# Softcapped attention: mask added ahead of exp, second exp for prob_hi, low parts on VectorE, sums by matmul with a column of ones

### What does this kernel compute?

```python
q = (x @ wq.T)...; k = (x @ wk.T)...; v = (x @ wv.T)...   # x 1024 x 256, 16 query heads, 4 key heads, 128 wide
q = q * rsqrt(mean(q * q, axis=-1) + 1e-6) * q_gamma      # k likewise
attn = einsum('bhtd,bhsd->bhts', q, k) * 128 ** -0.5
attn = 50.0 * tanh(attn / 50.0)
attn = where(causal, -inf, attn)                          # causal: strictly above the diagonal
attn = softmax(attn, axis=-1)
out = einsum('bhts,bhsd->bhtd', attn, v)                  # heads joined, then out @ wo.T
x = layernorm(x + out)
x = layernorm(x + experts(x))                             # 2 shared experts, 32 routed, top 6
```

### What does the change do?

The mask becomes 0 / -30000 and is added by VectorE to the tanh output; ScalarE takes a second exp of the same input straight into prob_hi; VectorE takes over all low parts, that of o from PSUM without the copy o_raw; the transposes with reductions become matmuls against two columns of ones. GpSimd keeps the pow of the inverse RMS. ScalarE's tanh is issued one step ahead, and VectorE's order within a step is new.

```diff
@@ gpsimd
-            nc.gpsimd.memset(causal[:], 1.0)
+            nc.gpsimd.memset(causal[:], 0.0)
+            nc.gpsimd.memset(ones[:], 1.0)
...
             def step(g, n, end):
-                if n < end and STEP_MASKS[n % NSTEP]:
-                    pool.wait_ge(exp_done.sem, exp_done.value(g, n))
...
-                        last = nc.gpsimd.tensor_tensor(part, part, causal[:, 0:blocks, :], ALU.mult)
...
-                for j, b in q_halves(n, (3, 2), end):
-                    q_lo(g, j, b)
                 for j, b in q_halves(n, (7, 5), end):
                     inverse_rms(g, j, b)
...
-                    lo(oT_lo[:, h % 2, cols], o_raw[:, b, :], oT_hi[:, h % 2, cols])
@@ scalar
+            def cap_scores(g, n, plan):
+                w = STEP_WIDTH[n % NSTEP]
+                act.wait_ge(scored.sem, scored.value(g, n))
+                if n >= 2:
+                    act.wait_ge(prob_hi_done.sem, prob_hi_done.value(g, n - 2))
+                nc.scalar.activation(capped[:, n % 2, 0:w], slot[plan["scores", n][0]][:, 0:w], ACT.Tanh,
+                                     scale=SCALE / CAP).then_inc(tanh_done.sem, 1)
             def step(g, n, end, plan):
+                for j in q_heads(n, 8, end):
+                    leave_slot(g, j, plan)
+                if n + 1 < end:
+                    cap_scores(g, n + 1, plan)
...
+                    if STEP_MASKS[n % NSTEP]:
+                        act.wait_ge(masked.sem, masked.value(g, mask_event(n)))
                     if n >= 2:
                         act.wait_ge(added.sem, added.value(g, last_add(n - 2)))
                     nc.scalar.activation(prob[:, s, 0:w], capped[:, s, 0:w], ACT.Exp,
                                          scale=CAP).then_inc(exp_done.sem, 1)
-                    if n % NSTEP in HI_ON_ACT:
-                        act.wait_ge(exp_done.sem, exp_done.value(g, n))
...
-                        nc.scalar.activation(prob_hi[:, s, 0:w], prob[:, s, 0:w], ACT.Copy)
+                    if n >= 2:
+                        act.wait_ge(weighted.sem, weighted.value(g, n - 2))
+                    nc.scalar.activation(prob_hi[:, s, 0:w], capped[:, s, 0:w], ACT.Exp,
+                                         scale=CAP).then_inc(prob_hi_done.sem, 1)
...
-                    nc.scalar.activation(o_raw[:, b, :], o_ps[b], ACT.Copy)
@@ vector
             def mean_square(g, j, b):
-                nc.vector.tensor_reduce(q_sum[:, b, :], norm_ps(j, b)..., AX.X, ALU.add)
-                nc.vector.tensor_scalar(q_var[:, b, :], q_sum[:, b, :], 1.0 / HD, RMS_EPS, ...)
+                nc.vector.tensor_scalar(q_var[:, b, :], sums_in(norm_ps(j, b)), 1.0 / HD, RMS_EPS, ...)
+            def mask_scores(g, n):
+                dve.wait_ge(tanh_done.sem, tanh_done.value(g, n))
+                for first, blocks, stride in STEP_MASKS[n % NSTEP]:
...
+                    last = nc.vector.tensor_tensor(part, part, causal[:, 0:blocks, :], ALU.add)
+                last.then_inc(masked.sem, 1)
             def step(g, n, end, plan):
+                if n + 1 < end and STEP_MASKS[(n + 1) % NSTEP]:
+                    mask_scores(g, n + 1)
+                if n < end:
+                    dve.wait_ge(exp_done.sem, exp_done.value(g, n))
+                    dve.wait_ge(prob_hi_done.sem, prob_hi_done.value(g, n))
...
+                    lo(prob_lo[:, s, 0:w], prob[:, s, 0:w], prob_hi[:, s, 0:w])
+                for p in pairs(n, 2, end):
+                    split_o(g, p)              # oT_lo = o_ps - oT_hi
+                for p in pairs(n, 3, end):
+                    nc.vector.reciprocal(inv_sum[:, p % NB, :], sums_in(x_ps[p % NB]))
+                for p in out_pairs(n, 0, end): # before: lag 1, at the head of the step
+                    add_head(g, p, plan)
...
+                # adds to prob_sum
+                for j, b in q_halves(n, (7, 5), end):
+                    mean_square(g, j, b)
+                for j, b in q_halves(n, (6, 4), end):
+                    normalise_q(g, j, b)
+                for j, b in q_halves(n, (3, 2), end):
+                    q_lo(g, j, b)
...
+                # low parts of wq, wo, k, v
@@ tensor
-            def turn(out, rows):
-                    mm = nc.tensor.transpose(out[:, i * P:(i + 1) * P], rows[:, i * P:(i + 1) * P], ident[:])
+            def sum_rows(out, rows):
+                    mm = nc.tensor.matmul(out[:, 2 * i:2 * i + 2], rows[:, i * P:(i + 1) * P], ones[:],
+                                          start=True, stop=True)
...
             def weigh(g, n):
...
-                            pe.wait_ge(o_hi_done.sem, o_hi_done.value(g, p - NB))
+                            pe.wait_ge(o_split.sem, o_split.value(g, p - NB))
```

More of the change, by code:

```diff
@@ L31 @@
 CAP, RMS_EPS, LN_EPS = 50.0, 1e-6, 1e-5
+MASKED = -30000.0
 SCALE = HD ** -0.5
@@ L63 @@
 PAIRS = NB * G
-HI_ON_ACT = (1, 3)
 HALF = NT // NB
@@ L185, in attention @@
         causal = sb("causal", [P, 2, P])
+        ones = sb("ones", [P, 2])
         q_square = sb("q_square", [P, T])
@@ L188, in attention @@
         q_raw_odd = sb("q_raw_odd", [P, T])
-        q_sum = sb("q_sum", [P, NB, HALF])
         q_var = sb("q_var", [P, NB, HALF])
@@ L201, in attention @@
         prob_sum = sb("prob_sum", [P, 2, NB, QB])
-        key_sum = sb("key_sum", [P, NB, HALF])
         inv_sum = sb("inv_sum", [P, NB, HALF])
-        o_raw = sb("o_raw", [P, NB, QB])
+        square_odd = sb("square_odd", [P, T])
         oT_hi, oT_lo = sb("oT_hi", [P, 2, T], F32R), sb("oT_lo", [P, 2, T], F32R)
@@ L223, in square_of, with sums_in @@
         def square_of(j):
-            return o_raw[:].rearrange("p b c -> p (b c)") if j < 2 and nth(j) % 2 else q_square[:]
+            return square_odd[:] if j < 2 and nth(j) % 2 else q_square[:]
+        def sums_in(bank):
+            return bank[:, 0:2 * HALF].rearrange("p (i c) -> p i c", i=HALF)[:, :, 0]
         def raw_of(j):
@@ L248, in attention @@
         q_turned = signal("q_turned", NB * G, credit=NB * KVH)
-        q_summed = signal("q_summed", NB * G, credit=NB * KVH)
         q_var_done = signal("q_var_done", NB * G, credit=NB * KVH)
@@ L263, in attention @@
         masked = signal("masked", 3 * G)
-        hi_act = signal("hi_act", len(HI_ON_ACT) * G)
-        hi_dve = signal("hi_dve", (NSTEP - len(HI_ON_ACT)) * G)
+        prob_hi_done = signal("prob_hi_done", STEPS)
         prob_split = signal("prob_split", STEPS)
@@ L270, in attention @@
         sums_turned = signal("sums_turned", PAIRS)
-        sums_done = signal("sums_done", PAIRS)
         inv_done = signal("inv_done", PAIRS)
@@ L276, in attention @@
         res_added = signal("res_added", PAIRS)
[L278 to L284, removed]
         def mask_event(n):
@@ L317, in _ @@
             nc.gpsimd.memset(ident[:], 0.0).then_inc(consts.sem, 1)
-            nc.gpsimd.memset(causal[:], 1.0).then_inc(consts.sem, 1)
-            pool.wait_ge(consts.sem, consts.value(0, 2))
+            nc.gpsimd.memset(causal[:], 0.0).then_inc(consts.sem, 1)
+            nc.gpsimd.memset(ones[:], 1.0).then_inc(consts.sem, 1)
+            pool.wait_ge(consts.sem, consts.value(0, 3))
             nc.gpsimd.affine_select(out=ident[:], in_=ident[:], compare_op=ALU.not_equal, fill=1.0, base=0,
                                     pattern=[[-1, P]], channel_multiplier=1).then_inc(consts.sem, 1)
-            nc.gpsimd.affine_select(out=causal[:], in_=causal[:], compare_op=ALU.is_ge, fill=0.0, base=0,
+            nc.gpsimd.affine_select(out=causal[:], in_=causal[:], compare_op=ALU.is_ge, fill=MASKED, base=0,
                                     pattern=[[0, 2], [1, P]], channel_multiplier=-1).then_inc(consts.sem, 1)
-            pool.wait_ge(consts.sem, consts.value(0, 4))
+            pool.wait_ge(consts.sem, consts.value(0, 5))
             def inverse_rms(g, j, b):
@@ L331, in inverse_rms @@
                                         ALU.pow).then_inc(q_rinv_done.sem, 1)
[L333 to L343, removed]
@@ L345, in step @@
-            def step(g, n, end):
-                if n < end and STEP_MASKS[n % NSTEP]:
-                    pool.wait_ge(exp_done.sem, exp_done.value(g, n))
-                    for first, blocks, stride in STEP_MASKS[n % NSTEP]:
-                        part = prob[:, n % 2, first:first + blocks * stride].rearrange(
-                            "p (b c) -> p b c", b=blocks)[:, :, 0:P]
-                        last = nc.gpsimd.tensor_tensor(part, part, causal[:, 0:blocks, :], ALU.mult)
[L353 to L360, removed]
-                for j, b in q_halves(n, (3, 2), end):
-                    q_lo(g, j, b)
+            def step(g, n, end):
@@ L363, in step @@
                 for j, b in q_halves(n, (7, 5), end):
                     inverse_rms(g, j, b)
[L365 to L385, removed]
             for j in FRONT[:-1]:
@@ L448, in step @@
                     wq_hi_half(g, 1)
+                for j in q_heads(n, 8, end):
```

(134 more changed lines are left out.)

### What did one profiled run look like?

One profiled execution on the slowest core, in us unless ns is written; L12 is line 12 of the kernel. 1 busy time (PEld: TensorE's weight loads), 2 busy tenths in 40 slices (PEclk: granted clock), 3 DMA queues, 4 the chain that ended last, 5 costly groups with the idle time before them and its releaser, 6 DMA issues. The chain is left out here.

```text
span 770.9 us, 10841 instructions
## 1 busy us (share of the span) xinstructions
PE 685.0 (89%) x3484; PEld 568.0 (74%) x3484; DVE 620.1 (80%) x1013; ACT 404.0 (52%) x472; POOL 272.6 (35%) x216
## 2 busy tenths in 40 slices
PE   4999989888888898898888875999999999999994
PEld 3887777777677776787766764778888888888883
DVE  3578999999999999999999998775666666566666
ACT  4576756675667557576666652334333333434332
POOL 1235657567663865655675532200000000000001
PEclk9999999899999999999999997899999999999998
DMA  7000000000000000000000001011121111111111
GB/s 272 1 1 1 1 28 1 1 2 28 27 0 0 0 0 27 0 0 0 0 0 0 1 1 38 22 42 54 41 54 41 54 42 46 49 41 54 41 34 54
DMA packets 18501, 21.19 MB, mean 27 GB/s; under 512 B 2480, under 2 KB 16688, under 8 KB 18480
## 3 DMA queue, kind: packets, MB, share of 16 engines
q1 hardware_dynamic: 18480, 20.92, 8.8%
HBM read 19.87 MB, written 1.05 MB: 27 GB/s over the span
## 5 line engine op out<-in xcount | busy, mean ns | idle before, releaser
L1080 ACT ACTIVATE hidden<-psum_moe,b 128x1024 f32<-128x1024 f32 x47 | 52.5, 1117 | 162.7 <-PE psum_moe L1318 162.7
L1179 DVE TENSOR_TENSOR h_lo<-gated,h_hi 128x1024 fp32r<-128x1024 f32 x45 | 55.1, 1225 | 85.3 <-ACT h_hi L1088 85.3
L453 ACT ACTIVATE capped<-psum_attn 128x1024 f32<-128x1024 f32 (+1 forms) x80 | 75.2, 940 | 76.7 <-PE psum_attn L698 76.4
L463 ACT ACTIVATE prob<-capped 128x1024 f32<-128x1024 f32 (+1 forms) x80 | 77.9, 974 | 59.5 <-DVE prob_sum L638 55.7
L542 DVE TENSOR_TENSOR prob_lo<-prob,prob_hi 128x1024 fp32r<-128x1024 f32 (+1 forms) x80 | 97.7, 1221 | 1.7
L1041 POOL TENSOR_TENSOR rstd<-ln_var_eps,minus_half 128x4 f32<-128x4 f32 x4 | 4.0, 1008 | 264.1 <-DVE ln_var_eps L1131 264.1
L638 DVE TENSOR_TENSOR prob_sum<-prob_sum,prob 128x512 f32<-128x512 f32 (+3 forms) x128 | 94.3, 737 | 2.8
L698 PE MATMUL psum_attn<-prob_hi,v_hi 128*128 128x512 f32 x192 | 73.0, 380 | 20.2 <-DVE prob_lo L542 19.3
L330 POOL TENSOR_TENSOR q_rinv<-q_var,minus_half 128x4 f32<-128x4 f32 x40 | 61.0, 1530 | 84.4 <-DVE q_var L578 84.4
L698 PE MATMUL psum_attn<-qT_hi,kT_hi 128*128 128x512 f32 x192 | 72.4, 377 | 15.3 <-DVE res L605 11.1
L352 POOL TENSOR_TENSOR prob<-prob,causal 128x256 f32<-128x256 f32 (+1 forms) x80 | 76.7, 975 | 24.4 <-ACT prob L463 24.4
(11 more groups left out here) (151 smaller groups left out, 1653.8 us busy)
## 6 DMA issues: line engine op xcount, KB each, us to landing
w_raw<-in_w SPq DMA_DIRECT2D x95, 128.0 KB, 2.1
wq_raw<-in_wq SPq DMA_DIRECT2D x4, 512.0 KB, 3.4
wo_raw<-in_wo SPq DMA_DIRECT2D x4, 512.0 KB, 3.3
prob_sum<-in_xT SPq DMA_DIRECT2D x2, 512.0 KB, 5.7
capped<-in_wkv SPq DMA_DIRECT2D x2, 512.0 KB, 6.4
res<-in_x SPq DMA_DIRECT2D x1, 1024.0 KB, 10.1
out_x<-result SPq DMA_DIRECT2D x2, 512.0 KB, 3.1
router<-in_router SPq DMA_DIRECT2D x1, 32.0 KB, 2.2
```

What stands on the lines that cost most here:

```text
L453: nc.scalar.activation(capped[:, s, 0:w], slot[plan["scores", n][0]][:, 0:w], ACT.Tanh, scale=SCALE / CAP).then_inc(tanh_done.sem, 1)
L463: nc.scalar.activation(prob[:, s, 0:w], capped[:, s, 0:w], ACT.Exp, scale=CAP).then_inc(exp_done.sem, 1)
L1080: nc.scalar.activation(hidden[:, s, :], slot[s], ACT.Relu, bias=bias).then_inc(relu_done.sem, 1)
L1179: nc.vector.tensor_tensor(h_lo[:, s, :], gated[:, s, :], f32(h_hi[:, s, :]), ALU.subtract).then_inc(h_split.sem, 1)
```

### How long did it take before?

| what | value |
|---|---|
| time, median of 3 runs | 768.91 us (768.89 to 772.6) |
| the profiled execution: span | 770.9 us |
| PE / DVE / ACT / POOL busy, whole span | 685.0 / 620.1 / 404.0 / 272.6 us |
| attention stage, and expert stage | about 0 to 470 us, and the rest |

### What did the forecast say?

VectorE bounded attention at 24.7 us a head; afterwards TensorE would, at about 21.6, with 22.8 estimated for imperfect meshing. 16 heads x 1.9 = 30 us plus 2 in the front: 769 - 32 = 737 us, range 716 to 756.

### Did it help?

The kernel now needs 24.7% more time.

| | before | after |
|---|---|---|
| time, median | 770.3 us (768.89 to 772.6, 4 runs) | 963.84 us (954.73 to 967.24, 4 runs) |
| ratio, 95% interval | | 1.2469 [1.2422, 1.2516] |
| profiled execution: span | 770.9 us | 964.6 us |
| PE / DVE / ACT / POOL busy | 685.0 / 620.1 / 404.0 / 272.6 us | 805.3 / 534.7 / 417.7 / 61.2 us |
| PE instructions | 3484 | 3772 |

The change makes the kernel about 193 us slower, all of it in attention, whose last residual add now starts at 667 us instead of 473. GpSimd's and VectorE's busy times fell as the change intends; TensorE's rose by 120 us and its idle time by another 73 (159.3 against 85.9).

What follows compares the result with a forecast made beforehand.

Steps and rivals of the forecast that it cites:

- Three engines near 90% won't mesh fully: Attention: VectorE, TensorE and ScalarE, all near 90% busy, overlap imperfectly, so a head was estimated at 22.8 us.
- 22.8 us a head: Attention: estimated time per head after the change, above TensorE's need of about 21.6 us.
- the 21.6 that TensorE was said to need: Attention: TensorE, 86 to 89% busy, needs about 21.6 us a head and becomes the bound.
- 1.9 us a head less: Attention: the gain per head, taken over 16 heads as 30 us.
- weigh for the low part of the old o: A head's second step: weigh now also waits for this low part, made after prob_lo; no separate size given.
- The 24.7 us a head: Attention before the change: VectorE's time per head, taken as the bound.
- VectorE's balance: VectorE in 100:460: 75 us leaves, 74 us arrives; some 55 us in 360 returns from operations slowed beside GpSimd.
- the 20.8 forecast: Attention: VectorE needs about 20.8 us a head once the slowdown beside GpSimd is returned.
- It keeps as many weight loads, and I count nothing: TensorE: does not get much lighter with the change, weight loads unchanged, so no gain was counted.
- The 2 us to be gained in the front: Front, ahead of the heads: 2 us gained where the reductions stood in the chain.
- The rival that I named: Attention steps: longer chain tanh, mask, exp, second exp, subtraction adds 0.3 us in 80 steps, 793 us; slower given 0.07.

### Why was the prediction wrong?

The forecast was 737 us, 32 us less than before; measured were 963.8 us, 193 us more.

**The main cause.** The change reorders VectorE's step. The q chain (mean square, inverse RMS, normalised query) stood near the head of the step, ahead of prob_lo, and now stands behind prob_lo, the residual add and the adds to prob_sum. TensorE, whose queue goes in program order, waits for that chain of the same step ahead of its next scores or of its weigh (the values times the probabilities). With the q chain alone moved back to the head, everything else as changed, the kernel took 784.6 us instead of 963.8: 179 of the 193 us.

The order does this only together with the rest of the change. The same move made in the kernel before, the q chain put last and nothing else, cost 43 us (815.9). The second ingredient is the residual add, which the change moves into the step of TensorE's own output. There VectorE waits for TensorE's output, and TensorE then waits for the q chain that VectorE does after it: a ring. With the residual add alone moved back the changed kernel took 879.6 us.

The idle stretches lower the clock as well. After TensorE had stood for 3.04 us the granted clock was 0.56 and 0.53, and matmuls of 512 columns started 0.43 us apart (303.47, 303.90, 304.32 in the trace) instead of 0.23 (310.07, 310.30). TensorE's busy time rose by 120 us, from 685.0 to 805.3. With the q chain first it was 710.3, and with the sums made by transposes again as well 686.2. So about 95 of the 120 us went with the order, where the mean granted clock of 100:400 was 0.77 instead of 0.95, and 24 with the new sums.

**The step that failed** was the one from busy time to time: "Three engines near 90% won't mesh fully", which made 22.8 us a head out of the 21.6 that TensorE was said to need. It took the order of the queues for a small loss of meshing. Forecast were 1.9 us a head less; measured were some 12 us a head more (193 us over 16 heads), nearly all of which the one move above gave back. I looked at one new wait (weigh for the low part of the old o, which the waits of TensorE in 100:400 do not show in any of the kernels) and not at the lines of the diff that put mean_square and normalise_q behind everything else; those two lines should have been compared with where TensorE waits for them. That waits for the inverse RMS already cost TensorE 11.0 us in 100:400 of the kernel before, with the chain near the head, was the warning.

**With the order repaired the forecast still misses.** The changed kernel with the q chain first took 784.6 us, and with transposes and reductions again as well 773.7, not 737. Three things are seen in the traces. The 24.7 us a head is VectorE's busy time (345.2 us in 100:460 over 14 heads), but the sum used it as the time that a head takes, which was 25.7 (360 / 14). TensorE needed 310.9 / 14 = 22.2 us a head in the kernel before, not 21.6. And TensorE's idle time did not shrink: 40.9 us of 300 in the 773.7 us kernel against 38.3 before. There it waited 22.0 us for the low part of k and 12.0 for that of q, both VectorE's now. Time returned to VectorE buys nothing unless TensorE can use it: with the q chain first VectorE was busy for only 73 to 76 us of every 100, TensorE for 89, and the kernel was no faster than before.

**VectorE's balance was right**, in direction and nearly in size. Work leaving and arriving would cancel, and the operations that stay would get back what they lose beside GpSimd. The 512-column add fell from 1739 to 682 ns, the 1024-column prob_lo from 1350 to 1224. With the q chain first VectorE was busy for 272.4 us in 100:460, about 14 heads, so 19.5 us a head against the 20.8 forecast. The Trainium skill, "SBUF — State Buffer", section "SBUF: two separate sides", describes a port pair shared by GpSimd and VectorE that one of them holds for a whole instruction; these durations agree, though no run here removed GpSimd's work alone.

**"It keeps as many weight loads, and I count nothing" was wrong.** A sum by matmul with float32 ones takes two weight loads and two matmuls where the transpose took one of each: for each of the two kinds of sum 176 matmuls against 88 in 300 us, together 41.7 us busy against 26.9 (13.6 + 13.3) before, and 3772 instructions against 3484 in the whole kernel. With the q chain first, putting transposes and reductions back took 784.6 us to 773.7. TensorE's busy time fell by 24 us, and a little under half of that came back as time.

**The 2 us to be gained in the front**, where the reductions stood in the chain, were a loss. The first tanh starts at 54.2 us in the changed kernel and at 49.7 before. With the transposes and reductions back it starts at 50.3.

**The rival that I named**, a chain of tanh, mask and two exps that sets each step, did not happen. With two exps and the q chain first TensorE waited 3.5 us for prob_lo in 300 us, less than the 8.3 before.

**Two columns and the clock.** With 128 columns of ones instead of 2 in the slow order, TensorE's idle time no smaller, the changed kernel took 927.4 us in its one run. Sums with so little moving data cost some 36 us there by a lower clock (0.78 against 0.86 in 300:400). With the q chain first, the clock was 0.95 with two-column sums and 0.93 to 0.97 with transposes, so this share appears only where the waits are.

**What stays open.** The q chain moved last brings the kernel before to 815.9 us; with the residual add in its old place the changed kernel, whose q chain is last too, still took 879.6 us. That gap of 64 us was not taken apart. Candidates are ScalarE's wait for q_norm, now at the head of its step (34.2 us in 100:400 of the changed kernel, 10.5 with the residual add back), and the halved clock in sums. In the kernel with the q chain first, three waits of up to 6.7 us for the low part of k, which VectorE now makes behind the adds, come to 20.0 us; moving that forward was not tried.

### What carries over to other kernels?

When a change moves operations within an engine's queue, list for each moved one who waits for it and what stands behind that waiter in its own queue; a result needed in the same step goes first, however little work it is. Freed time on the busiest engine is worth at most what the next engine can take, and a long idle gap on TensorE is paid twice, in the gap and in the slow stretch behind it. Count instructions, not only columns, when a transpose becomes a float32 matmul.

### What did the runs show of the hardware?

A float32 matmul with a 128x128 stationary operand and two moving columns appears as two weight loads of about 190 ns and two matmuls. In the first 60 us, at a granted clock of 1.00, 24 such sums kept TensorE busy for 5.5 us, 24 sums with 128 columns of ones for 5.8 us, and 24 float32 transposes of 128 columns, each with one load of 139 to 143 ns and one matmul, for 3.1 us. So 64 times the columns added 0.3 us, and twice the instructions 2.4.

The granted clock depended on what TensorE did between the waits: 0.78 with two-column sums and 0.86 with 128-column sums in 300:400, with no less idle time in 100:400.

VectorE's float32 adds from SBUF were up to 2.6 times longer beside GpSimd's elementwise work: 757 against 292 ns for 128 columns, 1739 against 682 for 512.
